# One shared-expert chunk ahead of the routed experts and three behind, with expert weights loaded in place

## What was changed

Chunk 1 of the shared expert moves from ahead of the routed tiles to behind them, where three chunks now run. The eight loads of expert weights no longer go through the staging buffers: each lands in the tile of its low half, four of them before most of the other weights are staged, ACT copies the high half out, and DVE subtracts in place. `combine` and the normalization of chunk 0 for the convolution move from behind the last shared chunk to the steps of that chunk, and its transposes go to other PSUM banks, ahead of the last `down`. In the DVE stream three steps of shared chunk 0 now stand between the steps that compute the row numbers, and the last three of the eight low halves stand between the first steps of the routed tiles.

```diff
-        for k in range(KT):
-            for e in range(0, E, half):
-                add_load([(guh[:, k, e:e + half, :], gul[:, k, e:e + half, :], w_gu_t[k * P:(k + 1) * P, e:e + half, :],
-                           P, (half, 2 * F))])
-        for e in range(0, E, half):
-            add_load([(d1h[:, e:e + half, :], d1l[:, e:e + half, :],
-                       w_down_t[e:e + half, 0:P, :].rearrange("e f d -> f e d"), P, (half, DM))])
-        for e in range(0, E, half):
-            add_load([(d2h[0:F2, e:e + half, :], d2l[0:F2, e:e + half, :],
-                       w_down_t[e:e + half, P:F, :].rearrange("e f d -> f e d"), F2, (half, DM))])
-        LOADS_B = len(loads)
+        parts = [slice(e, e + half) for e in range(0, E, half)]
+        placed = [(guh[:, k, es, :], gul[:, k, es, :], w_gu_t[k * P:(k + 1) * P, es, :]) for k in range(KT) for es in parts]
+        placed += [(d1h[:, es, :], d1l[:, es, :], w_down_t[es, 0:P, :].rearrange("e f d -> f e d")) for es in parts]
+        placed += [(d2h[0:F2, es, :], d2l[0:F2, es, :], w_down_t[es, P:F, :].rearrange("e f d -> f e d")) for es in parts]
+        LOADS_B = LOADS_A
+
+        def place(eng, i):
+            _, low, dram = placed[i]
+            eng.dma_start(low.bitcast(F32), dram).then_inc(s_pld[i], 16)
+
+        def placed_high(act, i):
+            high, low, _ = placed[i]
+            act.wait_ge(s_pld[i], 16)
+            nc.scalar.activation(high, low.bitcast(F32), ACT.Copy).then_inc(s_phi, 1)
+
+        def placed_low(dve, i):
+            high, low, _ = placed[i]
+            dve.wait_ge(s_phi, i + 1)
+            nc.vector.tensor_tensor(low, low.bitcast(F32), high.bitcast(F32), ALU.subtract).then_inc(s_elo, 1)
...
-        SHARED_FIRST = 2
+        SHARED_FIRST = 1
...
-            pe_norm(pe, 2 * NC)
...
-            dve.wait_ge(s_comb, TPC)
-            norm_moments(dve, 2 * NC)
-            norm_scale(dve, 2 * NC)
-            dve_rest(dve, 2 * NC)
-            split_low(dve, v, LOADS_C - 1)
...
-            for n in range(2, LOADS_A + 2):
+            for i in range(4):
+                place(sp, i)
+            for n in range(2, LOADS_A):
                 stage_weights(sp, n)
             xn_t = xn_dram.rearrange("(t p) d -> p t d", p=P)
             for c in range(NC):
                 sp.wait_ge(s_xhat, TPC * (NC + c + 1))
                 sp.dma_start(xn_t[:, c * TPC:(c + 1) * TPC, :], xhat[:, c * TPC:(c + 1) * TPC, :]).then_inc(s_xst, 16)
-            for n in range(LOADS_A + 2, LOADS_B):
-                stage_weights(sp, n)
+                if c == 1:
+                    sp.wait_ge(s_x1, NC)
+                    for i in range(4, 8):
+                        place(sp, i)
...
+            if n == 2 * NC:
+                return banks[(4, 7)[k]]
...
             exp(1)
+            for i in (0, 1):
+                placed_high(act, i)
             exp(2)
+            for i in (2, 3):
+                placed_high(act, i)
             exp(3)
...
             norm_high(act, NC)
-            split_high(act, 4)
             norm_sqrt(act, NC + 2)
             norm_high(act, NC + 1)
             logits_copy(0)
-            split_high(act, 5)
+            placed_high(act, 4)
             norm_sqrt(act, NC + 3)
             norm_high(act, NC + 2)
             logits_copy(1)
@@ -1236,8 +1247,8 @@
                 return
             act.wait_ge(s_lshift, 1)
             a(route[:, 1], route[:, 0], ACT.Exp).then_inc(s_lexp, 1)
-            for n in range(LOADS_A + 2, LOADS_A + NC):
-                split_high(act, n)
+            for i in (5, 6, 7):
+                placed_high(act, i)
...
                 for n in range(3 * first + 1, 3 * end):
                     silu(n)
                     high(n - 1)
-                    if n == 1 and first == 0:
+                    if n == 1:
                         rows_by_lane()
-                    if first == 0 and LOADS_A + NC + n - 1 < LOADS_B:
-                        split_high(act, LOADS_A + NC + n - 1)
+                    if n in (5, 6):
+                        split_high(act, LOADS_B + n - 5)
+                    if n == 9:
+                        norm_sqrt(act, 2 * NC)
+                if end == NC:
+                    norm_high(act, 2 * NC)
                 high(3 * end - 1)
...
-            for n in range(LOADS_B, LOADS_C - 1):
-                split_high(act, n)
-            act_norm(act, 2 * NC)
             split_high(act, LOADS_C - 1)
             mamba_act(act)
...
-            split_low(dve, v, LOADS_A)
-            split_low(dve, v, LOADS_A + 1)
+            placed_low(dve, 0)
+            placed_low(dve, 1)
...
-            split_low(dve, v, LOADS_A + 2)
+            placed_low(dve, 2)
...
             mult(0)
+            mult(1)
+            low(0)
...
             last.then_inc(s_inrow, 1)
+            mult(2)
+            low(1)
             mark_lanes(1)
+            low(2)
...
-            mult(1)
-            low(0)
-            split_low(dve, v, LOADS_A + 3)
+            placed_low(dve, 3)
+            add_shared(0)
+            placed_low(dve, 4)
 
             def shared(first, end):
-                if first:
-                    mult(3 * first)
+                mult(3 * first)
                 for n in range(3 * first + 1, 3 * end):
-                    if n > 1:
-                        mult(n)
+                    mult(n)
                     if n % 3 == 1 and n // 3 > first:
                         add_shared(n // 3 - 1)
-                    if n > 1:
-                        low(n - 1)
-                    if first == 0 and LOADS_A + NC + n - 1 < LOADS_B:
-                        split_low(dve, v, LOADS_A + NC + n - 1)
+                    low(n - 1)
+                    if n in (5, 6):
+                        split_low(dve, v, LOADS_B + n - 5)
+                    if n == 8:
+                        for k in range(TOPK):
+                            for t in range(TPC):
+                                combine(dve, t, k)
+                    if n == 9:
+                        dve.wait_ge(s_comb, TPC)
+                        norm_moments(dve, 2 * NC)
+                    if n == 10:
+                        norm_scale(dve, 2 * NC)
+                dve_rest(dve, 2 * NC)
                 low(3 * end - 1)
-
-            shared(0, SHARED_FIRST)
-            add_shared(SHARED_FIRST - 1)
+                add_shared(NC - 1)
+                split_low(dve, v, LOADS_C - 1)
...
             rows_low(0, 0)
-            for j in range(4):
+            placed_low(dve, 5)
+            rows_low(1, 1)
+            placed_low(dve, 6)
+            gated(0, 0)
+            placed_low(dve, 7)
+            for j in range(1, 4):
                 expert_step(j, j)
             with dve.Fori(1, SLOT_TILES // 4) as i:
                 for u in range(4):
@@ -1640,13 +1668,6 @@
             hidden_low(j - 1, j - 1)
             hidden_low(j, j)
             shared(SHARED_FIRST, NC)
-            for n in range(LOADS_B, LOADS_C - 1):
-                split_low(dve, v, n)
-            for k in range(TOPK):
-                for t in range(TPC):
-                    combine(dve, t, k)
-                    if t % 2:
-                        add_row_tile((NC - 1) * TPC + 2 * k + t // 2)
             if upto < 3:
                 return
             mamba_dve(dve)
...
-            for n in range(3, 3 * SHARED_FIRST):
-                shared(n, 0)
-            down(SHARED_FIRST - 1)
-
-            wait_split(pe, LOADS_A + NC - 1)
+            down(0)
+
+            pe.wait_ge(s_elo, 4)
             pe.wait_ge(s_slots, 1)
             pe.wait_ge(s_sadd, SHARED_FIRST * TPC)
 
@@ -1797,7 +1816,7 @@
 
             def project(j, u, e):
                 if isinstance(j, int) and j == 0:
-                    wait_split(pe, LOADS_B - 1)
+                    pe.wait_ge(s_elo, len(placed))
                 pe.wait_ge(s_egl, j + 1)
                 need(pe, s_yo, j - 1)
                 for k, (m, wh, wl) in enumerate(((P, d1h, d1l), (F2, d2h, d2l))):
@@ -1841,6 +1860,7 @@
             pe.wait_ge(s_yo, SLOT_TILES)
             for n in range(3 * SHARED_FIRST, 3 * NC):
                 shared(n, SHARED_FIRST)
+            pe_norm(pe, 2 * NC)
             down(NC - 1)
             if upto < 3:
                 return
```

More of the change, by code:

```diff
@@ L252, in build_program @@
         s_whi, s_wlo, s_wolo = sem("weights_high"), sem("weights_low"), sem("w_out_low")
-        s_elo = sem("expert_weights_low")
+        s_pld = [sem(f"expert_weights_placed{i}") for i in range(8)]
+        s_phi, s_elo = sem("expert_weights_high"), sem("expert_weights_low")
         s_wscaled = sem("w_out_scaled")
@@ L344, in wait_split @@
                 eng.wait_ge(s_wolo, 1)
-            elif LOADS_A <= n < LOADS_B:
-                eng.wait_ge(s_elo, n - LOADS_A + 1)
             else:
-                eng.wait_ge(s_wlo, n + (n < W_OUT) - (LOADS_B - LOADS_A) * (n >= LOADS_B))
+                eng.wait_ge(s_wlo, n + (n < W_OUT))
```

(2 more changed lines are left out.)

## What the kernel has to compute

```python
x = x + attention(layernorm(x))            # 32 heads, 4 groups

h = layernorm(x)                           # T = 2048 rows, 256 wide
scores = softmax(h @ gate_weight.T)        # 8 experts
topk_w, topk_idx = top_k(scores, 2)
topk_w = topk_w / (topk_w.sum(-1) + 1e-20)
g = silu(h @ w_gate[e].T) * (h @ w_up[e].T)       # F = 176 for each expert
y = sum over picked e of topk_w * (g @ w_down[e].T)
shared = silu(h @ sw_gate.T) * (h @ sw_up.T) @ sw_down.T   # FS = 352, every row
x = x + y + shared

x = x + ssd(causal_conv(layernorm(x) @ W_in)) @ W_out
x = x + swiglu_with_hadamard(x)            # H = 1024
```

## Baseline

| what | value |
|---|---|
| time, median of 3 runs | 708.95 us (704.07 to 712.29) |
| profiled execution, its own time | 710.79 us |
| span of that execution | 708.6 us |
| PE busy | 566.8 us (80%) |
| DVE busy | 474.0 us (67%) |
| ACT busy | 291.9 us (41%) |
| POOL busy | 229.6 us (32%) |
| PE busy, granted clock, from 100 to 130 us | 20.73 us, 0.74 |
| PE busy, granted clock, from 190 to 220 us | 28.87 us, 1.00 |
| PE busy, granted clock, from 250 to 280 us | 23.20 us, 0.94 |
| PE busy, granted clock, from 280 to 310 us | 25.33 us, 0.78 |

### One profiled run, no edit

How to read it: one execution, slowest core, us unless ns; L and a number is a source line. 1 busy time by engine, 2 the same in 40 slices (tenths; PEclk the granted TensorE clock), 3 DMA queues, 4 the chain that set the end, 5 groups by cost and what they waited for, 6 DMA issues and landing times. The chain is left out here.

```text
span 708.6 us, 9756 instructions
## 1 busy us (share of the span) xinstructions
PE 566.8 (80%) x3095; PEld 452.1 (64%) x3096; DVE 474.0 (67%) x934; ACT 291.9 (41%) x634; POOL 229.6 (32%) x182
## 2 busy tenths in 40 slices
PE   2721757799999995979878589999971597999997
PEld 1710436688888784757756356777650476889897
DVE  5999987444444247788874599999969854535341
ACT  2523442254454323777676334444441242423220
POOL 1075103043332043533000698788729300000000
PEclk9975786899999897799999899999995799999999
DMA  5211323033333322211000100000100000000001
GB/s 165 62 41 42 132 98 83 1 105 96 96 102 97 124 64 67 59 31 53 0 1 1 59 0 1 1 0 0 59 30 30 1 0 1 1 31 0 31 1 60
DMA packets 22640, 32.39 MB, mean 46 GB/s; under 512 B 3856, under 2 KB 18672, under 8 KB 22608
## 3 DMA queue, kind: packets, MB, share of 16 engines
q1 hardware_dynamic: 13584, 17.55, 7.7%
q0 software_dynamic: 3408, 9.31, 4.8%
q10 hardware_dynamic: 5616, 5.11, 2.1%
HBM read 22.66 MB, written 9.31 MB: 45 GB/s over the span
## 5 line engine op out<-in xcount | busy, mean ns | idle before, releaser
L1127 POOL DMA_INDIRECT gx<-normed_rows,row_i x39 | 38.4, 985 | 115.0 <-PE bank L1780 76.0
L1666 PE MATMUL bank<-K,xhat 128*128 128x128 f32 x128 | 25.8, 340 | 61.6 <-DVE xhat L1365 61.6
L389 PE MATMUL bank<-xTh,w1h 128*128 128x512 f32 x128 | 53.0, 414 | 16.7 <-DVE xTl L1387 15.6
L1666 PEld LDWEIGHTS bank<-K,xhat 128*128 128x128 f32 x128 | 18.3, 166 | 68.5 <-issue 59.0
L992 DVE TENSOR_TENSOR h_act<-h_act,bank 128x512 f32<-128x512 f32 x32 | 21.9, 687 | 54.1 <-ACT h_act L952 54.1
L1135 POOL DMA_INDIRECT xs<-slots_out,slot_i x32 | 35.6, 1112 | 65.2 <-DVE X L722 35.3
L696 POOL TENSOR_TENSOR R<-K,dts 128x1024 f32<-128x1024 f32 x16 | 31.2, 1948 | 69.2 <-DVE dts L817 69.2
L952 ACT ACTIVATE h_act<-bank 128x512 f32<-128x512 f32 x32 | 19.0, 598 | 78.4 <-PE bank L391 78.4
L391 PE MATMUL bank<-xTh,w1l 128*128 128x512 f32 x128 | 51.1, 399 | 0.0
L390 PE MATMUL bank<-xTl,w1h 128*128 128x512 f32 x128 | 50.9, 398 | 0.0
L745 DVE SCALAR_TENSOR_TENSOR cv<-xin,cw,cv 128x512 f32<-128x512 f32 x48 | 35.6, 744 | 16.7 <-ACT cv L570 16.7
(11 more groups left out here) (281 smaller groups left out, 1860.7 us busy)
## 6 DMA issues: line engine op xcount, KB each, us to landing
slots_out<-yo ACTq DMA_DIRECT2D x39, 128.0 KB, 1.7
stage<-in_w_gu_t SPq DMA_DIRECT2D x4, 704.0 KB, 4.6
X<-in_x SPq DMA_DIRECT2D x4, 512.0 KB, 6.7
normed_rows<-xhat SPq DMA_DIRECT2D x4, 512.0 KB, 2.9
stage<-in_w_t SPq DMA_DIRECT2D x4, 512.0 KB, 3.5
out<-X SPq DMA_DIRECT2D x4, 512.0 KB, 2.9
stage<-in_w_in SPq DMA_DIRECT2D x2, 644.0 KB, 5.0
stage<-in_w_down_t SPq DMA_DIRECT2D x2, 512.0 KB, 4.1
```

The lines of the kernel that those rows point to most:

```text
L389: nc.tensor.matmul(o, ah, bh, start=first, stop=False)
L1127: g.indirect_dma_start(gx[j % 4][:], None, xn_dram, bass.IndirectOffsetOnAxis(row_i[:, j:j + 1], 0)).then_inc(s_gx[j % 4], 16)
L1666: last = nc.tensor.transpose(norm_bank(n, k)[:, i * P:(i + 1) * P], xhat[:, c * TPC + i, k * P:(k + 1) * P], ident)
```

## A guess before measuring

Two stretches were taken to set the order: PE finishing two shared chunks before the routed tiles, and DVE and ACT work behind the last shared product. Sum: -16 + 12.7 - 10 + 2 = -11.3 us, so 697.5 us, range 690 to 708.

## Measured

New time over old: 0.9903, so faster.

The changed kernel takes 700.44 us (median of 15 runs, 698.81 to 703.22) against 707.26 us before (15 runs, 703.40 to 712.29): the ratio is 0.9903, with a 95% interval from 0.9883 to 0.9923. That is 6.8 us less, where 11.3 were forecast.

A forecast was written before the change was run, and what follows sets the result against it.

The forecast's parts named there:

- the likeliest outcome: Whole kernel: faster by over 1%, chance 0.68, against 0.26 for within 1% and 0.06 for slower by over 1%.
- the front: Ahead of the routed tiles: first tile at about 121 us, about 20 us off, 4 given back, so -16.
- the tail: Last shared product to first convolution tap: 21.3 us shrinks to about 11, combine and norm running beside matmuls: -10.
- Moving the chunk: One shared chunk goes from ahead of the routed tiles to behind: -16 us ahead, 12.7 more behind.
- The allowance: Shared steps behind the routed tiles: 2 us added for DVE steps that delay the matmuls there.
- Loads in place: Ahead of the tiles: three more splits before the first projection and ScalarE's expert-load wait, within 4 us given back.
- The strongest way to slower: Router delayed 5 us by expert loads, tiles start at 130, DVE gives the tail back: 713 us; slower chance 0.06.

## Review

### Why the prediction was right in direction and too large

The forecast was 697.5 us, 11.3 us below the 708.95 it started from; measured are 700.44 us, 6.8 below a median that, with more runs, is 707.26 itself. The range of 690 to 708 holds it; the likeliest outcome, faster by over 1%, was missed narrowly at 0.97%.

Some words for what follows: the front is all that runs ahead of the routed tiles; the steps are the eight intervals between DVE's nine products of the three shared chunks behind the tiles; the tail is from the last of these products to the first convolution tap, DVE's first step of the next layer.

**The main cause of the gain** is that the routed tiles no longer stand behind a second shared chunk. With the loads in place alone the kernel took 708.83 us, with the chunk moved as well 704.34, with combine and norm among its steps too 700.44. The chunk is cheaper behind the tiles, where it adds 12.6 us, than ahead of them, where its move frees 18.3. The first line is TensorE's front in the kernel with the loads in place alone, from the row numbers to the first tile: busy for 22.4 of 28 us, at a granted clock of 0.82. The second is its steps once the chunk is moved: 30.8 of 32 us, at 1.00.

```profile
112.00:140.00 28.00, 22.37 (x115) 19.12 (x115) 17.76 (x30) 5.37 (x10) 6.76 (x5) 0.82 0.07 19
```

```profile
228.00:260.00 32.00, 30.76 (x169) 25.41 (x167) 13.65 (x24) 9.74 (x17) 7.81 (x8) 1.00 0.18 59
```

(The columns are the stretch, its length, the busy us of PE, PEld, DVE, ACT and POOL, granted clock, DMA share and GB/s.)

**Moving the chunk: right, the front a little under.** The forecast gave the front 16 us and charged 12.7 behind, 3.3 net. Between the two kernels that differ by this move and VectorE's order of steps, the first tile comes 18.3 us earlier (139.0 to 120.7), the steps behind grow by 12.6 (18.1 to 30.7), and the first tap comes 4.8 us earlier. The forecast had charged the front 4 us, for more splits ahead of the first projection, a low clock when the tiles begin and a load that ScalarE waits for. Of that little came: in the changed kernel the clock was 1.00 from 119 to 149 us, and from the first routed tile to the last it took 102.1 us, 1.9 more than before. In the changed kernel the row numbers come 2.5 us later than before; 3.5 were forecast.

**The failed step: the tail.** Combine and norm of chunk 0 went from the tail to the steps. The forecast was that the tail of 21.3 us would shrink by 10, "less 2 for DVE steps that delay those matmuls", 8 net. The tail did shrink, by 8.2 us, to 13.1. But the delay was 5.7 us, not 2: with combine and norm put back behind, the steps took 30.7 us, with them among the steps 36.4. So the term was worth 2.8 us by the first tap, 3.9 by the medians and 1.8 by the ratios to the kernel before, in place of 8. The allowance named only DVE's steps, and not the square root that ScalarE must do in the midst of them. ScalarE's instructions ran in the order of its queue: it waited 2.91 us for the variance, with the next SiLU behind it, and loaded two tables of 1.28 us; TensorE stood still for 2.60 us, and the next 3.4 us ran at a granted clock of 0.52. With combine and moments moved one step earlier, and nothing else changed, the steps took 32.0 us and the kernel 694.33 (median of four runs, ratio 0.9756 to 0.9905), below the 697.5 forecast: that wait, with the low clock behind it, is 4.4 us of the 5.7.

The Trainium skill, page "TensorE: Matmul & The Clock Gate", section "Part 1: The HAM clock gate", says that TensorE's clock is throttled by default and released by activity, with two levels. The changed kernel's trace agrees: 1.00 up to the idle time, 0.52 in the stretch after it, 0.98 in the next, that is from 2.4 to 1.2 GHz and back.

**Loads in place: worth nothing alone, and needed for the rest.** The forecast gave them no gain and charged a part of 4 us for them. Alone they gave a ratio of 1.0015. But with the expert weights sent through the staging buffers again, in the otherwise changed kernel and with the last three splits between the first tiles as they land, the time was 709.96 us: the last split came 7 us later, and TensorE ran the first tiles at a granted clock of 0.50 for 10 us. The forecast didn't see that, in that order at least, the whole gain hangs on them.

**The rest of the difference** isn't the mechanism. The traces of before and after have their first taps 10.7 us apart and the same time after it (419.7 and 419.4 us), close to the 11.3 forecast; the medians are 6.8 apart. That closeness of the traces is luck, misses that cancel: by them the first shared product behind the tiles comes 20.6 us earlier (16 forecast), the steps take 18.2 us more (14.7 forecast, chunk and delay), and the tail 8.2 less (10 forecast). Both traces of the kernel before are longer than its median execution. Which stretch is shorter in its other executions stays open. The forecast also summed from such a trace, and from a median of three runs that lay 1.7 us above the median of fifteen.

The strongest way to slower, a router held up by 5 us and tiles at 130, did not come: the changed kernel's first tile is at 119.2, with row numbers 2.5 us later than before. ScalarE did wait for an expert load between the router's norms, for 1.01 us in the changed kernel's trace and for 2.66 in that of the kernel with the moments one step earlier.

### What to carry to other kernels

Work put into another stage's gaps must be costed by the queue it enters on every engine, not by its own length: one short instruction that waits for another engine (here a 0.2 us square root) holds all that is queued behind it, and the cure here was to have its input made a step earlier, not to take work away. A buffer scheme that costs nothing now can be what spoils a better order (staged weights gave all of the gain back here): try the buffer and the order together, since each alone may show no gain. And when moved work needs data from a gather, the steps that hide the gather must be long enough: with one chunk fewer behind the tiles the same combine waited 4.2 us.

### What the runs showed of the hardware

What an idle time of TensorE costs in the clock that follows is uneven. After 2.60 us of idleness the changed kernel had 3.4 us at 0.52, an estimated 1.6 us lost (3.4 times 0.48); with the weights staged again, 10 us at 0.50 came after 2.62 and 2.17 us, close together, an estimated 5 us lost. The stretch from the last routed low half to the first shared product took 8.6 and 7.3 us in the two traces of before, 7.5 in the changed kernel, 7.4 with the weights staged again, and 5.9 in the four other kernels that were run, with the same instructions there. It holds the same short idle times in the kernel before and in that with the loads in place alone (0.59 and 0.47 us), yet in the first TensorE was already slow when the shared steps began. The same matmul, the second of those steps, in the two timelines:

```profile
243.82 0.63 PE L390 MATMUL bank<-xTl,sguh 128*128 128x512 f32 x1
```

```profile
242.79 0.39 PE L398 MATMUL bank<-xTl,sguh 128*128 128x512 f32 x1
```

So up to some 3 us between two single traces can be whether and when the clock falls, and not the change; a table of moments over several kernels tells them apart.

A change of ScalarE's table costs 1.28 us here and nothing visible besides. In the kernel with combine and moments one step earlier, from the end of the copy at 251.15 us, through a table load, the square root and a second load, to the start of the SiLU at 253.98, it is 2.83 us: 1.28 twice and 0.20 with small gaps. The Trainium skill, page "ScalarE: Activation LUTs", section "What ACT_TABLE_LOAD costs", states 1283 ns for the load, which this trace confirms, and a drain of about 1380 ns with it, about 2.66 us for every switch; no such drain shows in these rows, and the measurement decides.
